# Expert tiles of the first five sequences run between the steps of the last sequence

## The diff under test

The routing groups become four, (0, 3), (3, 5), (5, 7) and (7, 8). After the second, a first table is made of `EARLY` = 24 full tiles, which the counts of five sequences always fill; the second table, made from the final counts, lists the other `TILES` - 24 = 55 (79 in all, where there were 80). The steps of the first tiles are woven, on TensorE, ScalarE and VectorE, between what is left for the last three sequences. GpSimd gives back results only after all its sends. ScalarE copies the results of the early tiles out of PSUM (VectorE those of the late ones), and for the early tiles there is one place in PSUM for the transposed hidden rows and one for the result. Loaded tiles have a ring of 14, results one of 24, both in SBUF that the sequences used. SyncE reads the counts for the plane loads before it has issued the last 14 tile loads, and issues all the padding. TensorE adds three sequences' planes at the end, VectorE five (two and six before).

```diff
-    ROUTE = [(0, 2), (2, 4), (4, 6), (6, 7), (7, 8)]
+    ROUTE = [(0, 3), (3, 5), (5, 7), (7, 8)]
-    LIVE = (TOP_K * TOK + E * (P - 1)) // P
-    RING = 8
-    TILES = (LIVE + RING - 1) // RING * RING
+    EARLY_GROUPS = 2
+    EARLY = (TOP_K * S * ROUTE[EARLY_GROUPS - 1][1] - E * (P - 1)) // P
+    TILES = (TOP_K * TOK + E * (P - 1)) // P
+    LATE = TILES - EARLY
+    BATCH = 8
+    XR, YR, BACK = 14, 24, 8
...
-        PE_SUMS = (NB - 2, NB - 1)
+        PE_SUMS = (NB - 3, NB - 2, NB - 1)
...
 # SyncE
             sp.wait_ge(s_table, 2)
-            first = registers(sp, t_row, 0, RING, E * REGION)
-            sp.wait_ge(s_pad, 16 * (E + 1))
-            for n in range(RT):
-                sp.wait_ge(s_sent[n], NT // RT * TOP_K * 16)
...
+            sp.wait_ge(s_sT, TB * NB)
+            for u in range(RT):
+                sp.wait_ge(s_sent[u], (TB * ROUTE[EARLY_GROUPS - 1][1] - u + RT - 1) // RT * TOP_K * 16)
+            for first in range(0, EARLY, BATCH):
+                for n, row in tile_rows(first):
+                    if n == EARLY - 2:
+                        send_padding(sp)
+                    load_tile(n, row)
+            sp.wait_ge(s_table, 4)
+            sp.wait_ge(s_pad, 16 * (E + 1))
+            for u in range(RT):
+                sp.wait_ge(s_sent[u], NT // RT * TOP_K * 16)
+            for first in range(EARLY, TILES, BATCH):
+                for n, row in tile_rows(first):
+                    if n == TILES - XR:
+                        sp.wait_ge(s_table, 5)
+                        counts = [held(sp, t_done, k * BACK, BACK, ...) for k in range(TOP_K)]
+                    load_tile(n, row)
             for k in range(TOP_K):
-                for u, count in enumerate(held(sp, t_done, k * RING, RING, 16 * (TILES // RING))):
+                for u, count in enumerate(counts[k]):
                     sp.wait_ge(s_back[u], count)
                 for b in range(NB):
                     sp.dma_start(planes[k][b]...)
...
 # GpSimd, after the loop over i
+            send(1, 0); residual_and_bias(NB - 2); send(1, 1); rstd(NB - 2, ...)
+            send(1, 2); residual_and_bias(NB - 1); send(1, 3); rstd(NB - 1, ...)
+            for k in range(4): send(2, k)
+            for k in range(2): send(3, k)
             for n in range(TILES):
                 give_back(n)
...
 # TensorE
             def hidden_by_width(n):
                 pe.wait_ge(e_h, n + 1)
-                if n >= 2:
+                if 1 <= n < EARLY:
+                    pe.wait_ge(e_hTc, n)
+                elif n >= EARLY:
                     pe.wait_ge(e_hTc, n - 1)
...
             def expert_out(n):
                 pe.wait_ge(e_hTc, n + 1)
-                if n >= 2:
-                    pe.wait_ge(e_yc, n - 1)
+                if 1 <= n <= EARLY:
+                    wait_out(pe, n - 1)
+                elif n > EARLY:
+                    wait_out(pe, n - 2)
...
+            start_experts()     # waits for s_table, s_dest of two groups, s_x1 of all; x_by_width(0)
+            steps(0, 1)
+            places(2)
+            normed_by_width(NB - 1)
+            steps(1, 3)
+            logits(NB - 1)
+            steps(3, 6)
+            places(3)
+            steps(6, TILES + 2)
...
 # ScalarE
+            def out_copy(n):
+                act.wait_ge(e_y, n + 1)
+                copy(yr[n % YR], y_place(n)).then_inc(e_ya, 1)
...
+            normed_rows(NB - 2, 0); normed_rows(NB - 2, 1); x_copy(0)
+            steps(0, 1); normed_by_width(NB - 1)
+            steps(1, 3); scores(3); normed_rows(NB - 1, 0); normed_rows(NB - 1, 1)
+            steps(3, TILES + 2)
...
 # VectorE
-            for i in range(NB + 5):
+            for i in range(NB + 3):
                 run(dequant_pair, i - 2, 3)
-                run_group(choose, i - 5)
+                if i - 5 < ROUTE[EARLY_GROUPS - 1][1]:
+                    run_group(choose, i - 5)
+                if i == ROUTE[EARLY_GROUPS - 1][1] + 5:
+                    tile_list(False)
                 run(adapter1_stats, i - 4)
...
-            tile_list()
-            for n in range(TILES + 2): ...
+            choose(2)
+            adapter1_stats(NB - 1)
+            adapter1_norm(NB - 1)
+            destinations(2)
+            steps(0, 2)
+            keep_logits(NB - 1)
+            steps(2, 5)
+            choose(3)
+            steps(5, 8)
+            destinations(3)
+            steps(8, 11)
+            tile_list(True)
+            steps(11, TILES + 2)
```

More of the change, by code:

```diff
@@ L60, in sb, with pair @@
             return ctx.enter_context(nc.sbuf_tensor(name, shape, dt))
+        halves = {}
+        def pair(name, cols):
+            halves[name] = sb(name, [P, 2 * cols])
+            return [halves[name][:, n * cols:(n + 1) * cols] for n in range(2)]
         def ps(name, cols):
@@ L96, in build @@
         b1b = [sb(f"b1b{n}", [A0, 1]) for n in range(2)]
-        ga0 = [sb(f"ga0_{n}", [P, D]) for n in range(2)]
-        be0 = [sb(f"be0_{n}", [P, D]) for n in range(2)]
+        ga0 = pair("ga0", D)
+        be0 = pair("be0", D)
         hT = sb("hT", [A0 + 1, S])
@@ L106, in build @@
         qT = [sb(f"qT{n}", [P, DK, S], BF16) for n in range(2)]
-        deq_bc = [sb(f"deq_bc{n}", [P, S]) for n in range(2)]
+        deq_bc = pair("deq_bc", S)
         gb = [sb(f"gb{n}", [P, 2, S + 2]) for n in range(2)]
@@ L113, in build @@
         q2T = sb("q2T", [P, FC, S], BF16)
-        wdn = [sb(f"wdn{n}", [P, DK, A1]) for n in range(2)]
-        wup = [sb(f"wup{n}", [P, D]) for n in range(2)]
+        wdn = [a.rearrange("p (k n) -> p k n", k=DK) for a in pair("wdn", DK * A1)]
+        wup = pair("wup", D)
         bdn = [sb(f"bdn{n}", [P, 1]) for n in range(2)]
-        bup = [sb(f"bup{n}", [P, D]) for n in range(2)]
-        ga1 = [sb(f"ga1_{n}", [P, D]) for n in range(2)]
-        be1 = [sb(f"be1_{n}", [P, D]) for n in range(2)]
+        bup = pair("bup", D)
+        ga1 = pair("ga1", D)
+        be1 = pair("be1", D)
         x1b = sb("x1b", [P, TB, D])
@@ L220, in build @@
         s_pad = sem("s_pad")
-        s_xr = [sem(f"s_xr{n}") for n in range(RING)]
-        s_back = [sem(f"s_back{n}") for n in range(RING)]
+        s_xr = [sem(f"s_xr{n}") for n in range(XR)]
+        s_back = [sem(f"s_back{n}") for n in range(BACK)]
         e_xT = sem("e_xT"); e_xTc = sem("e_xTc"); e_gu = sem("e_gu"); e_sg = sem("e_sg")
-        e_h = sem("e_h"); e_hT = sem("e_hT"); e_hTc = sem("e_hTc"); e_y = sem("e_y"); e_yc = sem("e_yc")
+        e_h = sem("e_h"); e_hT = sem("e_hT"); e_hTc = sem("e_hTc"); e_y = sem("e_y")
+        e_ya = sem("e_ya"); e_yc = sem("e_yc")
         e_home = sem("e_home")
@@ L245, in held, with wait_loaded, wait_out, wait_back @@
                 table[0:1, bass.ds(first, count)], engines=(eng.engine,), min_val=0, max_val=most)[1]
+        def wait_loaded(eng, n):
+            eng.wait_ge(s_xr[n % XR], 16 * (n // XR + 1))
+        def wait_out(eng, n):
+            if n < EARLY:
+                eng.wait_ge(e_ya, n + 1)
+            else:
+                eng.wait_ge(e_yc, n - EARLY + 1)
+        def wait_back(eng, n):
+            eng.wait_ge(s_back[n % BACK], 16 * (n // BACK + 1))
+        def hT_place(n):
+            if n < EARLY:
+                return p_tok[:, 1536:1536 + P]
+            return (p_a, p_c)[n % 2][:, 0:P]
+        def y_place(n):
+            if n < EARLY:
+                return p_tok[:, 1024:1024 + D]
+            return p_tok[:, 1024 + n % 2 * 512:1024 + n % 2 * 512 + D]
         def run(stage, b, *part):
@@ L264, in tiles_of, with send_padding @@
             return TB * ROUTE[h][0], TB * ROUTE[h][1]
-        def send_padding(eng, first):
+        def send_padding(eng):
             eng.wait_ge(s_padr, 1)
+            eng.dma_start(sent[E * REGION:E * REGION + P, :], pad[:]).then_inc(s_pad, 16)
             eng.wait_ge(s_cnt, 1)
-            for e, c in enumerate(registers(eng, cnt_i, 0, E, TOK)):
-                if e % 2 == first:
-                    eng.dma_start(sent[bass.ds(c + e * REGION, P), :], pad[:]).then_inc(s_pad, 16)
+            for first in range(0, E, BATCH):
+                for e, c in enumerate(registers(eng, cnt_i, first, BATCH, TOK)):
+                    eng.dma_start(sent[bass.ds(c + (first + e) * REGION, P), :], pad[:]).then_inc(s_pad, 16)
         w1f = zb[:, :, :].rearrange("p a b -> p (a b)")
@@ L346, in _ @@
-            sp.wait_ge(s_pad, 16 * (E + 1))
-            for n in range(RT):
-                sp.wait_ge(s_sent[n], NT // RT * TOP_K * 16)
[L349 to L355, removed]
+                if n >= XR:
+                    sp.wait_ge(e_home, n - XR + 1)
@@ new lines, in _ @@
+            sp.wait_ge(s_table, 4)
+            sp.wait_ge(s_pad, 16 * (E + 1))
+            for u in range(RT):
+                sp.wait_ge(s_sent[u], NT // RT * TOP_K * 16)
+            counts = []
+            for first in range(EARLY, TILES, BATCH):
+                for n, row in tile_rows(first):
+                    if n == TILES - XR:
```

(190 more changed lines are left out.)

162 lines of the change are left out of this document (59 added, 103 removed).

## The computation

```python
x = x + bit_ffn(adapter0(x))            # layer 0: 256 -> 1024 -> 256, ternary weights, conv over tokens
xf = adapter1(x).reshape(2048, 256)     # layer 1: down 256 -> 128, up 128 -> 256, layer norm
scores = sigmoid(xf @ router.T)         # 16 experts in 4 groups; best 2 groups kept, then the best 4 experts
combine = top4_weights(scores + bias)   # [2048, 16], four entries of a row are not zero
for e in range(16):
    y = (silu(xf @ w_gate[e].T) * (xf @ w_up[e].T)) @ w_down[e].T
    out = out + combine[:, e:e+1] * y
return x + out
```

## The kernel as it stood

| | before |
|---|---|
| median of 3 runs | 429.05 us |
| the profiled execution: its own time | 430.5 us |
| its span in the profile | 428.7 us |
| its mean granted TensorE clock | 0.88 |
| busy: PE, DVE, ACT, POOL | 75%, 68%, 45%, 42% |
| TensorE without an instruction | 240 to 260 us of the span |
| first tile's transposes start (chain of waits) | 263.21 us |
| last indirect transfer of results starts | 398.7 us |

### Profiler output for the unedited kernel

One profiled execution on the slowest core, in us unless ns is written; L12 is line 12 of the kernel. 1 busy time (PEld: TensorE's weight loads), 2 busy tenths in 40 slices (PEclk: granted clock), 3 DMA queues, 4 the chain that ended last, 5 costly groups with the idle time before them and its releaser, 6 DMA issues.

```text
span 428.7 us, 7149 instructions
## 1 busy us (share of the span) xinstructions
PE 320.3 (75%) x1788; PEld 255.4 (60%) x1788; DVE 290.1 (68%) x953; ACT 194.1 (45%) x379; POOL 179.4 (42%) x223
## 2 busy tenths in 40 slices
PE   0525879999796997788483005999999999999406
PEld 0313558788685886667362003888888888887102
DVE  0455599999999999996865920555556555565860
ACT  1082567778964788576322002434444344442001
POOL 2400002121114671388186770465656656566200
PEclk9999599999989896999755555999999999999758
DMA  2824635357552442156222594355555555558993
GB/s 81 275 76 78 125 94 189 97 172 217 153 171 58 105 97 65 41 121 102 71 88 81 176 226 126 106 159 159 146 159 160 163 155 161 164 149 259 302 312 115
DMA packets 56439, 61.65 MB, mean 144 GB/s; under 512 B 10946, under 2 KB 51533, under 8 KB 56400
## 3 DMA queue, kind: packets, MB, share of 16 engines
q1 hardware_dynamic: 46160, 41.19, 36.7%
q0 software_dynamic: 6912, 16.86, 11.3%
q10 hardware_dynamic: 3328, 3.15, 2.5%
HBM read 39.98 MB, written 23.28 MB: 148 GB/s over the span
## 4 chain that ended last, share of the span: by engine, by line
PE 39%; DVE 30%; issue 8%; POOL 8%; SPq 7%; DMA 5%; ACT 3%; DVEq 0%; POOLq 0%; ACTq 0%
PE p_tok L673 15%; PE p_tok L688 7%; POOL sent L437 6%; PE p_pair L664 4%; SPq L360 3%; DVE cb L981 3%; DVE q L995 3%; DVE gb L970 3%; DMA act<-in_w2T 2%; DVE cb L986 2%; PE p_tok L711 2%; SPq L244 2%; DVE ya L934 2%; DVE ya L930 2%; DMA xfT<-done 2%
## 5 line engine op out<-in xcount | busy, mean ns | idle before, releaser
L455 POOL DMA_INDIRECT done<-zb,home x80 | 79.3, 991 | 62.1 <-DVE zb L1192 61.5
L673 PE MATMUL p_tok<-gate_up,x1T 128*128 x320 | 84.2, 386 | 0.0
L1178 DVE SCALAR_TENSOR_TENSOR ya<-yk,act,p_tok 128x128 f32<-128x128 f32 x80 | 27.8, 347 | 71.9 <-ACT yk L869 71.9
L437 POOL DMA_INDIRECT sent<-rows,dest x64 | 63.7, 996 | 28.9 <-issue 17.2
L719 ACT ACTIVATE x1T<-p_pair 128x256 f32<-128x256 f32 x80 | 30.7, 383 | 65.4 <-PE p_pair L664 65.2
L673 PEld LDWEIGHTS p_tok<-gate_up,x1T 128*128 128x128 f32 x320 | 55.7, 194 | 4.5
L664 PE MATMUL p_pair<-ident,act 128*128 128x128 f32 x160 | 31.4, 279 | 23.9 <-DMA act<-sent 23.8
L688 PE MATMUL p_tok<-down,za 128*128 x160 | 47.8, 382 | 0.0
L664 PEld LDWEIGHTS p_pair<-ident,act 128*128 128x128 f32 x160 | 22.8, 144 | 32.5 <-DMA act<-sent 24.4
L869 ACT ACTIVATE yk<-p_tok 128x128 f32<-128x128 f32 x80 | 22.2, 277 | 39.7 <-PE p_tok L673 39.6
L1192 DVE COPY zb<-p_tok 128x256 f32<-128x256 f32 x80 | 33.1, 414 | 0.5 <-PE p_tok L688 0.3
(11 more groups left out here) (185 smaller groups left out, 680.3 us busy)
## 6 DMA issues: line engine op xcount, KB each, us to landing
act<-sent SPq DMA_DIRECT2D x80, 129.0 KB, 2.1
gate_up<-in_gate_upT SPq DMA_DIRECT2D x4, 1024.0 KB, 7.4
rows<-done SPq DMA_DIRECT2D x16, 256.0 KB, 4.7
xTb<-in_xT SPq DMA_DIRECT2D x8, 256.0 KB, 3.2
xs<-in_x SPq DMA_DIRECT2D x8, 256.0 KB, 3.9
ga<-in_l_gamma SPq DMA_DIRECT2D x16, 128.0 KB, 5.7
be<-in_l_beta SPq DMA_DIRECT2D x16, 128.0 KB, 6.4
down<-in_downT SPq DMA_DIRECT2D x4, 512.0 KB, 8.5
```

Source lines behind the costliest of these rows:

```text
L437: pool.indirect_dma_start(out=sent[:, :], in_=rows[:, t % RT, c, :], in_offset=None, out_offset=bass.IndirectOffsetOnAxis(ap=dest[:, t, c: ...
L455: pool.indirect_dma_start(out=done[:, :], in_=yr[u], in_offset=None, out_offset=bass.IndirectOffsetOnAxis(ap=home[:, u:u + 1], axis=0), bo ...
L673: ins = pe.matmul(p_tok[:, n % 2 * 512:n % 2 * 512 + 2 * HI], xTe[n % 2][:, k, :], gate_up[:, bass.ds(e, 1), k, :], start=k == 0, stop=k = ...
L1178: dve.scalar_tensor_tensor(he[n % 2], sg[n % 2], xr[u][:, D + 1:D + 2], p_tok[:, n % 2 * 512 + HI:n % 2 * 512 + 2 * HI], ALU.mult, ALU.mul ...
```

## Timing with the edit

Change in run time: -6.2%.

The changed kernel takes 401.92 us (median of 4 runs, 401.51 to 402.66) against 428.56 us of the kernel before, measured beside it. The ratio is 0.938, with a 95% interval of 0.9344 to 0.9416.

What follows compares the result with a forecast made beforehand. It took the half-clocked wait for GpSimd's last sends, TensorE's tile pace, then the plane loads after the loop as bounds. Sum: 429 - 35 - 1.6 + 24 - 17, about 399 us, range 386 to 413.

Steps and rivals of the forecast that it cites:

- The tiles start at about 228 us instead of 263.2: Start of the tile loop: tiles start once the last sequence's adapter is through TensorE, at 228 us, 35 us earlier.
- One tile fewer saves 1.6 us: Tile loop, paced by TensorE at 1.62 us per tile: one tile fewer saves 1.6 us.
- 24 us are given back by stalls, TensorE's own insertions and the half clock: Early tile loop: routing work standing between tiles and the half clock add 24 us to the sum.
- 10 us for stalls behind VectorE: Early tile loop: 10 us of stall for the last sequence's choice, destinations and the second table together.
- 5 for TensorE's own insertions: Early tile loop: 5 us for the transposes, logits and places that TensorE does in between.
- 9 for the half clock: Early tile loop: 9 us because the early tiles run partly at TensorE's half clock.
- the strongest way to a slower kernel: Half clock through 24 early tiles (39 us more), doubled VectorE insertions, 35 us tail: about 450 us; slower by over 1% 0.04.
- The loop ends 12.5 us earlier: End of the tile loop: near 381 us instead of 393.5.
- The tail is 17 us shorter: Behind the loop: plane loads overlap the loop, leaving sums and stores, about 18 us instead of 35.
- the ring: Tile loads: a ring of 14 has the last issued 14 tiles, 23 us, before loop end, so plane loads overlap.
- GpSimd's late start with the results costs nothing: GpSimd: sends done by about 268 us, then 79 results at about 1.27 us each, done by about 370.
- The backlog: GpSimd's results waiting behind its sends: worked off at about 1.27 us each against TensorE's 1.62 per tile.

## Looking back

### Why the prediction was right, and which of its steps were not

The main cause of the 26.6 us (428.56 to 401.92) is that expert tiles start before the last routed rows are sent. In the changed kernel with all tiles put behind the routing in the instruction order (not woven), the time was 401.50 us; with the first tile load made to wait for all sends as well, it rose to 422.67 us: 21.2 us. The second cause is that the plane loads start while tiles still run. With them held back until 8 tiles were left, and the counts that they wait for read between them, the changed kernel took 408.89 us, 7.0 us more; with the reads alone moved back it took 402.68 us, within the spread. Undone together with the first cause, this part cost 8.8 us. With both undone the kernel took 431.44 us, 3.7 us more than the kernel before (427.78 us beside it). The third sequence that TensorE adds at the end costs 2.3 us in the changed kernel: with two it took 399.64 us. If it costs as much with both causes undone, which was not run, about 1.4 us of the surplus are left or, with the tile that was saved, 3 us; they were not taken apart.

The prediction said 399 us and 386 to 413; 401.92 us came. Point by point:

- **The tiles start at about 228 us instead of 263.2, 35 us earlier, when the last sequence's adapter is through TensorE.** They start at 225.69 us, 37.5 us earlier, but the wait that ended last was another one. TensorE's last adapter matmul ended at 220.2 us, and it then stood idle for 5.5 us, until GpSimd's sends of the early rows had landed (222.5 us) and the first tile was loaded. The number is close; the step that it was derived from is wrong.
- **One tile fewer saves 1.6 us.** A tile takes 1.63 us in the loop of either kernel; the term agrees with that and was not measured alone.
- **24 us are given back by stalls, TensorE's own insertions and the half clock.** From first transposes to last expert output it is 150.4 us; before it was 132.9, or 131.3 with one tile fewer. So 19.1 us are given back. The prediction had 10 us for stalls behind VectorE, 5 for TensorE's own insertions and 9 for the half clock. TensorE stood idle for 10.9 us between the first transposes and 263.77 us: 5.7 behind the second table (7.2 us on VectorE), 2.7 around the choice for the last sequence (5.8 us on VectorE), and 2.5 behind ScalarE's two table loads, scores and copies of rows, which the prediction did not have. The other 8.2 us are insertions and half clock together, against 14: the clock was at 0.93 to 1.00 in the stretches from 230 to 260 us, and down to 0.66 only in that from 260 to 270. So the strongest way to a slower kernel that the prediction named, the half clock through all 24 early tiles, did not come.
- **The loop ends 12.5 us earlier.** The last expert output is 20.0 us earlier: -37.5 - 1.6 + 19.1.
- **The tail is 17 us shorter, 18 us instead of 35, since only the sums and stores stay behind the loop.** This step failed: behind the last expert output there were 32.6 us, and there are 24.2, so 8.4 us less. (The prediction's 35 counted from a loop end at 393.5 us, but the last output matmul of the kernel before starts at 396.1.) Planes 0 and 1 do overlap the loop, loaded from 352.7 us on. But the first load of plane 2 waits for results of the last experts until 371.1 us, five microseconds before the last tile's output matmul. Then the issues of planes 2 and 3, about 0.5 us each, follow one after the other; the one that TensorE's sums wait for is the fourteenth of sixteen, at 378.16 us. Its landing takes 6.5 us, and behind it stand 12.3 us of sums on TensorE. The prediction had taken the ring for the limit of the last planes, where it is the limit of the first ones only.
- **GpSimd's late start with the results costs nothing: sends done by about 268 us, all results by about 370.** It cost nothing that the chain shows: the results start at 263.2 us, about 1.3 us apart at first and then 1.63, the tiles' pace, and the last one starts at 378.7. Done by 370 could not be, as GpSimd cannot give back a result before TensorE has made it, and the last one was made after 376.1. The backlog was about 10 tiles, not 24, for only that many of the 24 early tiles were through when the sends ended.

The loop's gain was put 7.5 us too small and the tail's 8.6 too large. That they cancelled is luck, and so is how near the total came.

What the prediction did not see is that the weaving earns nothing. With all tiles after the routing, but still ahead of the last sends, the kernel took 401.50 us against 401.92, and the intervals (0.9353 to 0.9413 of the kernel before, and 0.9344 to 0.9416) leave room for a microsecond or two either way. The traces tell how. Without weaving, from the last sequence's norm to the end of the second table (221.88 to 244.6 us), VectorE is busy for 17.4 of 22.7 us, and every tile needs VectorE too. Woven, that work ends at 263.0, 18 us later. Weaving starts the tiles 10.1 us earlier (first transposes at 225.69 against 235.83 us), but TensorE is busy for only 6.81, 8.08 and 6.23 of 10 us in the stretches from 240 on, and the eleventh tile's output begins at 264.22 against 265.60 us. Of the 10.1 us 1.4 are left. Then the woven kernel, after 5.7 us without work on TensorE, runs at half clock until about 269 us, where the other has run full since 250 us at a granted clock of 0.96 to 1.00; that takes the rest, and the last expert outputs start at 376.1 and 375.3 us. How much of the balance is ScalarE's part or VectorE's order was not taken apart by a run.

The Trainium skill, page "Perfetto Trace Analysis", section "Optimization Strategy", says that a kernel whose busiest engine changes over time may gain from interleaving its regimes. Here the overlap of GpSimd's sends with the tiles gained 21.2 us, and the interleaving of the instructions on the other three engines nothing.

### What to carry to other kernels

When a compute loop waits for a long row of sends, find the earliest part of its work that needs none of the late ones, and let that part start: here five of eight sequences always gave 24 full tiles, of which ten had been computed when the sends ended. Before weaving such work into an instruction order that another engine's chain governs, try it plainly behind that chain; the start ahead of the late sends may be the whole gain. And look at what each late load waits for: a deeper ring frees the loads that wait for the ring, not those that wait for the last results.

### What the runs showed of the hardware

- In the sends, a GpSimd instruction for an indirect transfer of 128 rows mostly takes 0.96 us with 0.30 us to the next one, and the last of a series of them lands 2.5 to 2.8 us after its start. The Trainium skill, page "Perfetto Trace Analysis", section "Summary: the profiler window per engine type", says that for such a transfer the profile's interval ends with the writing of the descriptors and hides the movement of the data; the trace agrees (0.96 us against 2.5 to 2.8).
- Eight counts read into SyncE's registers take about 2.8 us in a row, 0.53 us for the first instruction and 0.15 us for each that follows, spaced by 0.25. Moved out of the chain they gained nothing that four runs can tell from zero (402.68 us with the reads back between the planes, against 401.92).
- TensorE's granted clock was at the lower level (0.50, 1.2 GHz) from 230 to 240 us without weaving, with TensorE busy for 5.06 of 10 us, and 0.93 in the same stretch woven, with 7.97 us. In the woven kernel TensorE stood idle for 2.2 us at 243 us and the stretch from 240 to 250 us was at 1.00; it stood idle for 5.7 us before 263.77 us, and the 6.2 us behind that were at 0.59. The gate-and-up matmuls of one tile took 1.71 us at the lower level and 0.87 at the full one.
